# Two attention layers with experts on one core: a new order of the attention steps, and other PSUM banks for the work beside them

**Trace summary.** The page is one execution under the profiler, slowest core; times in us unless marked ns, Lnnn a source line. Parts: engine busy times, 40 slices in busy tenths (PEclk is TensorE's granted clock), DMA queues, the critical chain, the costliest instruction groups (busy, mean ns, idle before and its releaser), DMA issues.

```text
span 577.2 us, 8805 instructions
## 1 busy us (share of the span) xinstructions
PE 527.3 (91%) x3285; PEld 385.0 (67%) x3285; DVE 257.5 (45%) x767; ACT 209.1 (36%) x431; POOL 85.5 (15%) x125
## 2 busy tenths in 40 slices
PE   2998999889989998898698998999999999999995
PEld 1455455553788997665344443675589999999994
DVE  5476677563247364473645651435142222222220
ACT  2444444343346563235535354222112222222221
POOL 2400600022102200200000000004502111222222
PEclk9999999998999999568979898999999999999998
DMA  8400007994113221460000002003888666677612
GB/s 300 162 1 0 1 2 230 367 362 130 37 36 103 76 79 37 161 196 0 2 0 1 2 0 83 27 1 120 337 255 268 209 208 213 229 238 238 229 21 33
DMA packets 42435, 72.06 MB, mean 125 GB/s; under 512 B 3405, under 2 KB 33037, under 8 KB 42384
## 3 DMA queue, kind: packets, MB, share of 16 engines
q1 hardware_dynamic: 33648, 60.65, 30.8%
q0 software_dynamic: 4336, 6.75, 5.3%
q10 hardware_dynamic: 4400, 4.01, 2.3%
HBM read 56.88 MB, written 14.51 MB: 124 GB/s over the span
## 4 chain that ended last, share of the span: by engine, by line
PE 54%; DVE 4%; issue 3%; ACT 3%; DMA 3%; another core or an unknown queue 1%; POOL 1%; DVEq 0%; POOLq 0%; ACTq 0%
PE PS L1704 15%; PE PS L1719 8%; PE PS L733 5%; PE PS L744 4%; PE PS L1613 4%; PE PS L761 3%; PE PS L1490 2%; PE PS L1501 2%; PE PS L1624 2%; PE PS L321 2%; DMA VR<-scratch_rows 1%; PE PS L751 1%; ACT W L989 1%; DMA out<-PR,slots 1%
## 5 line engine op out<-in xcount | busy, mean ns | idle before, releaser
L897 DVE TENSOR_REDUCE W<-PS 128x2 f32<-128x512 f32 x128 | 84.9, 687 | 67.8 <-PE PS L733 58.0
L733 PE MATMUL PS<-W 32*128 32x256 f32 x512 | 98.1, 437 | 6.8 <-ACT W L595 5.3
L1704 PE MATMUL PS<-PR,W 128*128 128x128 f32 x836 | 96.5, 275 | 0.0
L744 PE MATMUL PS<-W 32*128 32x512 f32 x256 | 93.7, 663 | 2.0 <-ACT W L989 1.3
L1704 PEld LDWEIGHTS PS<-PR,W 128*128 128x128 f32 x836 | 94.9, 192 | 0.1
L733 PEld LDWEIGHTS PS<-W 32*128 32x128 f32 x512 | 64.6, 205 | 40.0 <-issue 18.8
L1719 PE MATMUL PS<-W,PR 128*128 x228 | 52.5, 380 | 0.8 <-ACT PR L2357 0.8
L2408 POOL DMA_INDIRECT out<-PR,slots x19 | 29.5, 1555 | 130.0 <-ACT PR L2357 126.6
L1719 PEld LDWEIGHTS PS<-W,PR 128*128 128x128 f32 x228 | 41.9, 190 | 6.1 <-issue 1.2
L989 ACT ACTIVATE PR<-PS 128x512 f32<-128x512 f32 x64 | 34.9, 599 | 20.6 <-PE PS L744 20.4
L989 ACT ACTIVATE W<-PS 128x512 f32<-128x512 f32 x64 | 34.9, 598 | 19.4 <-PE PS L744 17.5
(11 more groups left out here) (264 smaller groups left out, 643.5 us busy)
## 6 DMA issues: line engine op xcount, KB each, us to landing
W<-in_rguT SPq DMA_DIRECT2D x19, 1408.0 KB
W<-in_L_ffn_W SPq DMA_DIRECT2D x16, 512.0 KB, 9.9
...
scratch_x<-W SPq DMA_DIRECT2D x1, 2048.0 KB, 14.7
...
```

The source lines that it names most:

```text
L733: m = pe.matmul(PS[:, u % 3, q * FK:(q + 1) * FK], QT[r:r + 32, g, c:c + 128], KT[r:r + 32, g, b * FK:(b + 1) * FK], start=True, stop=True)
L744: pe.matmul(PS[:, 3 + u % 3, :], KT[r:r + 32, g, b * FK + kb * 128:b * FK + (kb + 1) * 128], QT[r:r + 32, g, 512 * b:512 * (b + 1)], start ...
L897: dve.tensor_reduce(NM[:, s % 2, q:q + 2, c], PS[:, u % 3, :].rearrange("p (q n) -> p q n", q=2), AX, ALU.max).then_inc(sem("m_free"), 1)
L1704: m = pe.matmul(PS[:, bank, j * 128:(j + 1) * 128], W[:, o:o + 128], XS[:, r % 2, k, :], start=(k == 0), stop=(k == 1))
```

**Timings so far.**

| what | us |
|---|---|
| median of three runs | 577.53 (577.28 to 578.51) |
| profiled execution | 578.49, of which the span of the trace 577.2 |
| PE busy | 527.3 (91%) |
| DVE, ACT, POOL busy | 257.5 (45%), 209.1 (36%), 85.5 (15%) |
| layer 0's attention, first turned maxima to the first expert instruction | 47.89 to 150.65 |
| layer 1's attention, first turned maxima to the shared expert | 245.79 to 355.60 |

**Computes.**

```
x = x + L0_attention(layernorm(x), ctx, mask)          # q, k, v with biases; softmax; @ Wo.T + bo
x = x + L0_experts(layernorm(x))                       # top 1 of 8, gelu, times its gate
x = x + L1_attention(layernorm(x), ctx, mask)          # q, k, v = layernorm(. @ W) * g + b
x = x + L1_experts(layernorm(x))                       # shared (silu(h @ g.T) * (h @ u.T)) @ d.T
                                                       # + top 2 of 7 routed ones
```

**Patch.**

- **Maxima a step and a half ahead.** Before step 0, four score tiles of step 1 are made as well. `pe_step(n)` then has four gaps, each of two scores and two weights: scores 4 to 7 of step `n+1` in gaps 0 and 1, scores 0 to 3 of step `n+2` in gaps 2 and 3. The maxima of step `n+1` are turned and added after gap 2 of step `n`.
- **Order of heads for the weights.** `HEADS_W` takes heads 2, 3, 0, 1: the two scores and two weights of a gap lie on four different groups of 32 rows.
- **Outputs in halves.** The first four matmuls of step `n` (keys 0 to 127) end step `n`, the other four come after gap 1 of step `n+1`. The turned outputs come in gap 0 of step `n+2`, and the division with them.
- **Side jobs in the two rings.** They no longer use banks 6 and 7 but take a place in banks 0 to 2 (`BESIDE_M`) or 3 to 5 (`BESIDE_E`), and release it like a score or weight tile. The counts of a batch are two halves in two gaps. `close0` and `project0` move to step 5, `rows0_0` and the logits to step 7; ranks and the projection of layer 1's keys come after step 7.
- **Layer 1's front.** The statistics of `x1_1` are finished on DVE, and its rows normalised on ACT, ahead of step 0; `x1_1` is turned in step 0, `q1_1` projected in step 0, its statistics come in step 1, `q1t1_g` at the end of step `1 + g`.
- **Other engines.** `pool_norm` is gone: DVE makes all statistics and all four rows of `rows0_0` and of `rows1_0` in step 6. POOL's later work and SP's copy of `X` wait on the new ring semaphores.

In the changed kernel the lines are: scores L764, weights L774, turned maxima L783, outputs L795, turned outputs L808, turned rows L333, projection L364, logits L1398, ranks L1476 to L1481, maxima L956, their addition L962, division L968 and L970, exp L1084.

The diff, cut to its core:

```diff
+    HEADS_W = (2, 3, 0, 1, 6, 7, 4, 5)
+
+    BESIDE_M = {(0, 0, 1): ["wg"], (0, 1, 1): ["count0_0"], (0, 1, 3): ["count0_1"], (0, 2, 1): ["count1_0"],
+                (0, 2, 3): ["count1_1"], (0, 5, 1): ["close0_1"], (0, 5, 3): ["project0_0", "project0_1"],
+                (0, 7, 1): ["rows0_0_1"], (1, 0, 0): ["x1_1_1"]}
+    BESIDE_E = {(0, 5, 1): ["close0_0"], (0, 7, 1): ["rows0_0_0"], (1, 0, 0): ["x1_1_0"], (1, 0, 2): ["q1_1_0", "q1_1_1"]}
+    BESIDE_E.update({(1, 1 + g, 3): [f"q1t1_{g}"] for g in range(NG)})
...
+    def ring_uses():
+        m, e = [], []
+        for l in range(NB):
+            m += [("top", l, 0, i) for i in range(8)] + [("top", l, 1, i) for i in range(4)]
+            for n in range(STEPS):
+                tops = [("top", l, n + 1, i) for i in range(4, 8)] + [("top", l, n + 2, i) for i in range(4)]
+                for gap in range(4):
+                    m += [top for top in tops[2 * gap:2 * gap + 2] if top[2] < STEPS]
+                    m += BESIDE_M.get((l, n, gap), [])
+                    e += [("weights", l, n, k) for k in (2 * gap, 2 * gap + 1)]
+                    e += BESIDE_E.get((l, n, gap), [])
+        return ordered(m), ordered(e)
...
+    def m_claim(use):
+        if M_USES[use] > 3:
+            pe.wait_ge(sem("m_free"), M_USES[use] - 3)
+        return m_bank(use)
...
-    def pe_outputs(l, s):
+    def pe_outputs(l, s, kb):
         b, g = s // 4, s % 4
-        claim(6, ("outputs", l, s))
-        pe.wait_ge(*at(l, "e_free", 8 * s + 8))
-        for kb in range(2):
+        if kb == 0:
+            claim(6, ("outputs", l, s))
+        pe.wait_ge(*e_freed(("weights", l, s, 4 * kb + 3)))
+        for j in range(4):
+            h = 4 * g + j
+            m = pe.matmul(PS[32 * j:32 * j + 32, 6, :], VV[:, 2 * b + kb, h * VW:h * VW + 32], PX[s % 2][:, 4 * kb + j, :],
+                          start=(kb == 0), stop=(kb == 1), skip_group_check=True)
+        if kb:
+            filled(6, m)
...
+    def turn_ring(use, rows):
+
+        turn4(e_claim(use + "_0"), rows, 0).then_inc(sem("e_full"), 1)
+        turn4(m_claim(use + "_1"), rows, 1).then_inc(sem("m_full"), 1)
...
+            elif (n, gap) == (5, 1):
+                pe.wait_ge(sem("free7"), USES[7][("turned", 0, 3)])
+                turn_ring("close0", rows_for(0, 0))
+            elif (n, gap) == (5, 3):
+                pe.wait_ge(sem("wp_3"), 16)
+                pe.wait_ge(*e_freed("close0_0"))
+                pe.wait_ge(*m_freed("close0_1"))
+                for j in range(2):
+                    project_half(m_claim(f"project0_{j}"), j, 3, 0).then_inc(sem("m_full"), 1)
...
-            if (s, i) == (1, 5):
+            if (n, gap) == (0, 0):
                 pe.wait_ge(sem("x1_rows"), 8)
-                turn_batch("x1_1", rows_for(0, 1))
-            elif (s, i) == (1, 7):
-                project_batch("q1_1", "x1_1", 2, 1)
+                turn_ring("x1_1", rows_for(0, 1))
+            elif (n, gap) == (0, 2):
+                pe.wait_ge(*e_freed("x1_1_0"))
+                pe.wait_ge(*m_freed("x1_1_1"))
+                for j in range(2):
+                    project_half(e_claim(f"q1_1_{j}"), j, 2, 1).then_inc(sem("e_full"), 1)
+            elif 1 <= n < 5 and gap == 3:
+                if n == 1:
+                    pe.wait_ge(sem("q1_rows"), 4)
+                turned_heads(e_claim(f"q1t1_{n - 1}"), RB[1], n - 1).then_inc(sem("e_full"), 1)
+            elif (n, gap) == (7, 1):
                 turn_rows(1, 0)
...
             pe.wait_ge(*at(1, "masked", 4))
             pe.wait_ge(*at(1, "qt", 4))
             for i in range(8):
                 pe_scores(1, 0, i)
+        pe_scores(l, 1, 0)
+        pe_scores(l, 1, 1)
+        pe_turn_max(l, 0)
+        pe_scores(l, 1, 2)
+        pe_scores(l, 1, 3)
...
-    def pe_step(l, s):
-        more = s < 7
-        if more:
-            pe_scores(l, s + 1, 0)
-            pe_scores(l, s + 1, 1)
-        if (l, s) == (0, 5):
-            pe.wait_ge(sem("wp_3"), 16)
-            project_batch("project0", "close0", 3, 0)
-        pe_turn_max(l, s)
-        if (l, s) == (0, 7):
-            taken(6, "rows0_0")
-            pe.wait_ge(sem("wgc"), 2)
-            logits_pe(0, 0, 4, 2).then_inc(sem("logits_ps"), 1)
-        if l == 0 and s == 1:
-            pe.wait_ge(sem("vals"), 4)
-        if s:
-            pe_outputs(l, s - 1)
-        for i in range(4):
-            if more:
-                pe_scores(l, s + 1, 2 + i)
-            pe_weights(l, s, i)
...
+    def pe_step(l, n):
+
+        pe_scores(l, n + 1, 4)
+        pe_weights(l, n, 0)
+        pe_scores(l, n + 1, 5)
+        pe_weights(l, n, 1)
+        pe_turn_out(l, n - 2)
+        pe_beside(l, n, 0)
+        pe_weights(l, n, 2)
+        pe_weights(l, n, 3)
+        pe_scores(l, n + 1, 6)
+        pe_scores(l, n + 1, 7)
+        pe_outputs(l, n - 1, 1)
+        pe_beside(l, n, 1)
+        two = n + 2 < STEPS
+        pe_weights(l, n, 4)
+        if two:
+            pe_scores(l, n + 2, 0)
+        pe_weights(l, n, 5)
+        if two:
+            pe_scores(l, n + 2, 1)
+        pe_turn_max(l, n + 1)
+        pe_beside(l, n, 2)
+        pe_weights(l, n, 6)
+        pe_weights(l, n, 7)
+        if two:
+            pe_scores(l, n + 2, 2)
+            pe_scores(l, n + 2, 3)
+        if n == STEPS - 1:
+            pe_turn_out(l, n - 1)
+        pe_outputs(l, n, 0)
+        pe_beside(l, n, 3)
...
+    def dve_first(l, beside, late=iter(())):
+        for i in range(8):
+            dve_top(l, 0, i)
+            beside(i)
+        dve_top(l, 1, 0)
+        next(late, None)
+        dve_top(l, 1, 1)
+        dve_add_max(l, 0)
+        next(late, None)
+        dve_top(l, 1, 2)
+        next(late, None)
+        dve_top(l, 1, 3)
+        next(late, None)
...
+    def dve_step(l, n, v, late):
+
+        for gap in range(4):
+            s, first = (n + 1, 4 + 2 * gap) if gap < 2 else (n + 2, 2 * gap - 4)
+            for i in (first, first + 1):
+                if s < STEPS:
+                    dve_top(l, s, i)
+                    next(late, None)
+                if gap == 1 and i == 6 and n > 1:
+                    dve_divide(l, n - 2, v)
+            if gap == 2 and n + 1 < STEPS:
+                dve_add_max(l, n + 1)
+            dve_beside(l, n, gap)
+        if (l, n) == (0, 0):
+            mask_keys(0, 3)
+
...
+    def act_step(l, n):
+
+        for gap in range(4):
+            act_weights(l, n, 2 * gap)
+            act_weights(l, n, 2 * gap + 1)
+            if gap == 1 and n:
+                act_take_out(l, n - 1)
+            act_beside(l, n, gap)
...
     def fast_pe():
         for s in range(4, 8):
             pe_step(0, s)
-        pe_outputs(0, 7)
+        ranks_pe(0).then_inc(sem("ranks"), 1)
+        pe_outputs(0, 7, 1)
+        pe.wait_ge(sem("wp_0"), 16)
+        for j in range(4):
+            m = projected(j // 2, j, 0, CTf, KCOLS[j])
+            if j % 2:
+                m.then_inc(sem("nk_ps"), 1)
+        pe_turn_out(0, 7)
         pe.wait_ge(*at(1, "wp_1", 16))
         for j in range(4):
             m = projected(3 + j // 2, j, 1, CTf, KCOLS[j])
             if j % 2:
                 m.then_inc(sem("nv_ps"), 1)
-            if j == 1:
-                pe_turn_out(0, 7)
         turn_batch("close1", rows_for(0, 1))
...
         def rows_early():
-            for _ in range(4):
-                yield
-            dve.wait_ge(sem("deviations"), 1)
-            for j in (0, 1):
-                normal_dve("rows0_0", j, OB[:, 0, j, :], X[:, j, :]).then_inc(sem("rows"), 1)
-                yield
+            dve.wait_ge(*m_freed("project0_1"))
+            yield from statistics(v, "rows0_0", rows_of(0))
+            yield from dve_rows(0, 0)
 
         dve.wait_ge(sem("x_bo"), NT)
-        for s in range(4, 7):
-            late = aggregates(v, COLUMN["rows0_0"], rows_of(0)) if s == 5 else rows_early() if s == 6 else empty
+        for s in range(4, 8):
+            late = rows_early() if s == 6 else empty
             dve_step(0, s, v, late)
-            if s == 4:
-                dve_xt("close0", 0)
             whole(late)
-            if s == 5:
-                dve.memset(junk[:, :], 0.0).then_inc(sem("moments"), 1)
-            if s == 6:
-                dve_xt("rows0_0", 0)
-        dve_add_max(0, 7)
...
+        def queries_norm():
+            dve.wait_ge(*e_freed("q1_1_1"))
+            yield from statistics(v, "q1_1", [RW[:, j, :] for j in range(4)])
+
+        def rows_early():
+            yield from statistics(v, "rows1_0", rows_of(0))
+            yield from dve_rows(1, 0)
+
+        dve_first(1, beside, late)
+        whole(late)
         for s in range(8):
-            if s == 2:
-                dve.wait_ge(*full_free(6, "q1_1"))
-                dve.wait_ge(*full_free(7, "q1_1"))
-                late = statistics(v, "q1_1", [RW[:, j, :] for j in range(4)])
+            late = queries_norm() if s == 1 else rows_early() if s == 6 else empty
```

(44 more changed lines are left out.)

355 lines of the change are left out of this document (156 added, 199 removed).

**Forecast.** PE sets the pace, with DVE's and ACT's latency exposed inside its steps. Layer 0's -10.5 and layer 1's -15.7 sum to -26.2: 552.3 from the profiled 578.49, given as 551 against 577.53; range 541 to 566.

**Outcome.** Faster: a run takes 5.1% less time than it did.

The changed kernel takes 549.52 us (median of 10 runs; before, in the same runs, 578.23): a ratio of 0.949, with an interval of 0.945 to 0.953. The forecast was 551. The profiled execution took 551.28, its span is 550.0, where it was 577.2; that is -27.2, with -26.2 forecast. One of the ten runs took 1729.49 us at a granted clock of 1.00; it does not enter the ratio, and its cause is not known.

What follows compares the result with a forecast made beforehand.

Steps and rivals of the forecast that it cites:

- The plain step: Attention step without side jobs: four groups, two turns, two output halves, 7.44 us; with waits 7.9, taken as 8.0.
- the exposed latency of DVE and ACT: Plain step before the change, 9.70 us: a PE step with DVE's and ACT's latency exposed in its middle.
- The chain that I read first: Profile's chain that ended last: mostly PE's lines; the attention's scores, weights, outputs and turns are 13% of the span.
- Layer 0: Attention of layer 0 up to its experts: 138.6 instead of 150.65, -12.0; with 1.5 kept back, -10.5 us.
- 7 us of room: Layer 0's end: zeroing of `scratch_x` lands near 122.5 if 2 earlier; the scatter needing it goes to about 130.
- the 1.5 which I kept back for transfers: Layer 0: 1.5 us taken off the gain of 12.0 for transfers that do not move.
- The new wait ahead of L333: Layer 1, step 0: PE's queue waits from 251 for the rows of `x1_1`, there at 255.5.
- I add 3.5 for the clock: Layer 1, steps 2 to 4: 3.5 us added to 25.7 for low clock behind the wait for turned queries.
- The groups are not four wide: Rival, plain steps: one late bank stops the other ring, groups take 2.0, step 11.1; 591 us; chance 0.08.
- DVE becomes the bound: Rival, plain steps: PE waits for DVE in each pair of gaps, step 9.2; 566 us; chance 0.12.
- Low clock in layer 1's front: Rival: PE at half level from the wait at 251 to that at 283, about 9 lost; 560 us; chance 0.12.
- The 8 us that I set against the change: Plain steps: three more tile-shape changes at 0.2 each over 13 steps, 8 us off the gain if laid on top.

Runs made afterwards that it cites:

- The run with the lead and the rings: Changed kernel with eight outputs in a row behind gap 1 and turned outputs in gap 3 of the same step: 559.6 us, ratio 0.967.

**Why the prediction was right, and where it missed.**

- **The plain step.** Forecast 8.0, measured 7.99, and by its parts: groups of 1.09, 1.30, 1.09 and 1.35, where 1.09 with 0.25 and 0.2 added in gaps 1 and 3 was forecast. The half outputs are 0.99, not 0.96. Layer 0's steps 0 to 6, from first weight to first weight, took 8.1, 9.9, 10.8, 9.1, 8.1, 13.1 and 8.0: 67.2 for 67.1, each within 0.2.
- **What makes it.** I argued with the exposed latency of DVE and ACT, without saying which edit removes it. The runs name it: without the lead of the maxima nothing of the gain is left (583.6), without the halves nearly all is (552.8), without the later turn three quarters (559.1). The order of heads is needed as well: without it the kernel is slower than before (671). For the 2.0 of the second of two neighbouring groups in the kernel before I named DVE's late bank. DVE need not be late for it: with the early turn gap 1 takes 2.00 too, while DVE is idle for 0.62 ahead of its next tiles and PE's load waits 0.62 for ACT's exp. The chain that I read first gives no more than a hint, since the page follows it back only to 178.57: its 13% is of layer 1's attention alone.
- **Layer 0.** -9.4 for -10.5. The first weight of step 0 came at 50.64, not 49.0: the first turned maxima are 0.72 later (they came between 47.1 and 48.6 in all these runs), and from them it is 2.03, where I had priced one turn and two scores at 1.1. That is the microsecond by which PE was late, with 0.7 won back at the end. The step that failed is "7 us of room" for the scatter: I looked at the zeroing of `scratch_x`, which had room, and not at the ranks, which the change had put behind two turns and outputs. PE was done with the turns ahead of the experts at 139.62, for 138.6, and waited 1.63 for rows; the run with earlier ranks takes that wait away. That the 1.5 which I kept back for transfers nearly covers it is luck, as transfers were not its cause.
- **Layer 1's front.** By the time since the first turned maxima, the rows of `x1_1` were there at 9.74 (forecast 9.7), and the wait for the queries was 5.11 (about 5) and ended at 35.6 (37.0). The new wait ahead of L333 came as said.
- **Layer 1 behind that wait.** -20.0 for -15.7; the term "I add 3.5 for the clock" was mis-sized. Step 2 took 10.08 from one turned queries to the next, and later steps 8.57: the clock cost 1.5. Nor did the end lose clock: its stretch has 1.00. These 2.0, with the 1.4 by which the wait ended earlier, are most of the 4.3.
- **Behind layer 1.** +1.6 that I did not forecast: I took the last turned outputs as part of the attention, while they now stand in the shared expert and wait for a division that DVE has behind that expert's first tile. So 552.3 came out near 551.28 partly because misses of both signs met: 1.1, 0.65 and 1.6 one way, 4.3 the other. That part is luck.
- **Rivals.** "The groups are not four wide" did not happen; the run that forces it took 671 us, far above the 591 that I worked out, since I priced the width at full clock. "DVE becomes the bound" holds in no plain step, only in the few with other DVE work. "Low clock in layer 1's front" did not happen either: from 253.33 to 264.50, behind the new wait, PE had 1.00.

As to the rule of the Trainium skill, "TensorEngine Tiling (Array Packing)", "Tiling Modes", that a change of tile shape drains PE: the trace agrees that a change costs something, and gives the price; that it is a drain, no run shows. Two halves of the outputs take 1.00 and 0.99 and the whole takes 1.85, so one more change costs 0.14. The run with the lead and the rings has two such changes fewer than the one with the early turn, in the step with the turned queries, and takes 0.29 less at the same gaps: 0.14 again in the outputs and 0.16 where the two turns stand side by side. The 8 us that I set against the change did not come on top: a turn and a four-wide group took 0.58 and 1.09 as before, with the change at their end inside.
